# Gathering expert rows four tiles ahead in place of three

**Profile.** The page is one execution under the profiler, slowest core; times in us unless marked ns, Lnnn a source line. Parts: engine busy times, 40 slices in busy tenths (PEclk is TensorE's granted clock), DMA queues, the critical chain, the costliest instruction groups (busy, mean ns, idle before and its releaser), DMA issues.

```text
span 933.1 us, 17914 instructions
## 1 busy us (share of the span) xinstructions
PE 762.4 (82%) x5188; PEld 335.5 (36%) x5189; DVE 540.2 (58%) x1199; ACT 535.0 (57%) x705; POOL 490.0 (53%) x384
## 2 busy tenths in 40 slices
PE   5679999999999999999999958624988778887800
PEld 2311222222222222222222206523877667776700
DVE  5586776777777677767776217694333233333357
ACT  4616877878787777877787675422323233333315
POOL 3653646455554645455464605055656566676562
PEclk8957999999999999999999988555999899999955
DMA  5733652222222232222222123200111111112144
GB/s 177 241 106 125 239 167 63 77 71 64 73 61 74 58 80 65 67 71 63 74 58 68 30 64 101 64 0 23 42 42 45 42 42 42 42 48 39 38 143 135
DMA packets 56124, 72.85 MB, mean 78 GB/s; under 512 B 14010, under 2 KB 37050, under 8 KB 55706
## 3 DMA queue, kind: packets, MB, share of 16 engines
q1 hardware_dynamic: 50106, 60.48, 22.7%
q0 software_dynamic: 5120, 10.50, 4.3%
q10 hardware_dynamic: 864, 1.45, 0.5%
HBM read 36.77 MB, written 18.58 MB: 59 GB/s over the span
## 4 chain that ended last, share of the span: by engine, by line
PE 57%; DVE 14%; issue 9%; DMA 9%; POOL 5%; ACT 3%; SPq 2%; DVEq 0%; ACTq 0%; POOLq 0%
PE bank L483 14%; PE bank L505 12%; PE bank L509 10%; PE bank L628 7%; DVE neg_max L1016 6%; DMA v_all<-first_norm,arena 5%; PE bank L641 4%; PE bank L421 4%; POOL v_all L903 3%; PE bank L429 2%; DVE wgate L1236 2%; POOL expert_rows L920 2%; DVE arena L1167 1%; PE bank L613 1%; ACT arena L768 1%
## 5 line engine op out<-in xcount | busy, mean ns | idle before, releaser
L1016 DVE TENSOR_REDUCE neg_max<-bank 128x1 f32<-128x512 f32 x512 | 324.2, 684 | 138.9 <-PE bank L421 130.9
L736 ACT ACTIVATE arena<-bank 128x1024 f32<-128x1024 f32 x256 | 262.3, 1025 | 123.2 <-PE bank L509 120.0
L421 PE MATMUL bank<-arena 48*128 48x512 bf16 x512 | 183.5, 401 | 8.4 <-DVE neg_max L1016 3.3
L847 POOL TENSOR_TENSOR l_buf<-e_buf,l_buf 128x1024 f32<-128x1024 f32 x32 | 75.3, 2354 | 203.7 <-ACT e_buf L701 203.7
L505 PE MATMUL bank<-mask,fold 128*64 128x512 f16 x1024 | 161.1, 395 | 1.7 <-DMA arena<-m_parts 1.7
L509 PE MATMUL bank<-arena 50*128 50x512 bf16 x512 | 155.8, 385 | 0.0
L628 PE MATMUL bank<-e_buf,arena 128*128 128x256 f16 x960 | 124.1, 282 | 20.6 <-DVE e_buf L1201 10.5
L483 PE MATMUL bank<-arena,v_cur 128*9 128x512 f32 x1024 | 133.9, 594 | 4.8 <-ACT o_sb L749 1.2
L1207 DVE SCALAR_TENSOR_TENSOR mask<-bank,mask 128x512 f32<-128x512 f32 x80 | 55.3, 691 | 132.6 <-ACT mask L801 132.6
L920 POOL DMA_INDIRECT expert_rows<-l_buf,arena x80 | 79.2, 990 | 69.8 <-ACT l_buf L793 51.1
L628 PEld LDWEIGHTS bank<-e_buf,arena 128*128 x960 | 94.0, 101 | 40.0 <-issue 27.2
(11 more groups left out here) (178 smaller groups left out, 735.0 us busy)
## 6 DMA issues: line engine op xcount, KB each, us to landing
mask<-arena SPq DMA_DIRECT2D x128, 128.0 KB, 2.3
arena<-qk_parts SPq DMA_DIRECT2D x62, 96.0 KB
wup<-expert_rows SPq DMA_DIRECT2D x16, 256.0 KB, 3.2
arena<-qk_parts SPq DMA_DIRECT2D x62, 64.0 KB
qk_parts<-arena SPq DMA_DIRECT2D x4, 768.0 KB, 4.0
qk_parts<-wup SPq DMA_DIRECT2D x4, 768.0 KB, 5.9
head_outputs<-o_sb SPq DMA_DIRECT2D x128, 18.0 KB
arena<-qk_parts SPq DMA_DIRECT2D x66, 32.0 KB
```

The costliest lines, as they stand in the source:

```text
L421: mm(sm[c % 2], qs[r][0:MROW, b * L + c * P:b * L + (c + 1) * P], ks[r][0:MROW, b * L:(b + 1) * L], start=True, stop=True).then_inc(S["sm_ ...
L736: A(probs[kc][:, half * 1024:(half + 1) * 1024], st[half][:], ACT.Exp, scale=TPMS).then_inc(S["exp_done"], 1)
L847: nc.gpsimd.tensor_tensor(l_buf[:], e_buf[par][:], l_buf[:], ALU.subtract).then_inc(S["mask_sub"], 1)
L1016: V.tensor_reduce(neg_max[:, r, c16:c16 + 1], sm[c16 % 2], AX.X, ALU.max, negate=True).then_inc(S["sm_done"], 1)
```

**Starting point.**

| what | value |
|---|---|
| median of 3 runs | 939.83 us (937.56 to 941.09) |
| profiled execution | 934.91 us, span 933.1 us |
| PE busy | 762.4 us (82%) |
| DVE busy | 540.2 us (58%) |
| ACT busy | 535.0 us (57%) |
| POOL busy | 490.0 us (53%) |
| POOL gathers (L903) | x80, 977 ns each |
| POOL scatters (L920) | x80, 990 ns each |
| chain that ended last: DMA of gathered rows | 5% |
| the same: POOL gathers / scatters | 3% / 2% |

**Computes.**

```python
# x: (8, 512, 128); T = 4096 tokens of 128
x = layernorm(x + attention(x))           # 16 heads, with a position mask
logits = x @ wg.T + bg                    # 8 experts
vals, idx = top_k(logits, 2); weights = softmax(logits masked to the top 2)
for e in range(8):
    g = x @ Wgate[e].T                    # 128 -> 512
    u = x @ Wup[e].T
    h = g * sigmoid(g) * u
    out = out + h @ Wdown[e].T * weights[:, e:e+1]
x = layernorm(x + out)
```

**Modification.** The constant AHEAD becomes 4. The number of slots, XR, stays 4, so the gather of tile i+4 in step i goes into the slot of tile i.

```diff
 XR = 4
-AHEAD = 3
+AHEAD = 4
```

**Effect.** The kernel now needs 4.3% less time.

The changed kernel takes 897.88 us (897.24 to 899.51, 4 runs) against 938.69 us before (934.56 to 941.09, 4 runs): ratio 0.9572, 95% interval 0.9534 to 0.961, so 40.8 us less. The profiled executions differ by 35.4 us in span (933.1 to 897.7); the profile of before was taken in one of its shorter runs. The last scatter starts at 853.58 us, against 889.02 us before: also 35.4 us. So in the profiles the whole difference lies ahead of the last scatter, and the part behind it is unchanged.

The account below looks back on a forecast made before the run. A loop through POOL over two tiles was taken to bound the kernel, with POOL's 5.2 us per tile next. Waits of 18.7 and 9.3 us, together 28 us, less a little given back, made 24 us: 916 us, range 907 to 928.

Parts of the forecast that it names:

- The main cause: Expert stage: a POOL loop of copy, scatter, gather, landing and transpose, some 11 us over two tiles, holds TensorE.
- nothing is added: Expert stage: AHEAD = 4 adds no work; the slot is free, POOL keeps four indirect DMAs per tile, 5.2 us.
- the feared way to about 950 us: Rival: gather before scatter delays scatters, result buffers free late, DVE's wait holds up the tile; about 950 us; slower 0.04.
- the pace after the change: Expert stage: some 34 late tiles go from 6.14 to 5.3 to 5.5 us, giving 22 to 29 us.
- POOL's limit: Expert stage: four indirect DMAs at 1.29 us each, 5.2 us per tile, are the next limit, under today's 6.14.
- irregular stalls: Expert stage: with POOL's 5.2 us they give a little of the gain back, so 24 us was taken.
- TensorE's own pace: Expert stage: TensorE is busy for only 40.96 / 8.14 = 5.0 us of each tile's 6.14 us.
- The sum of waits, 28 us: Expert stage: removed are TensorE's gather waits, 18.7 us, and the gate matmul's waits for late rows' split, 9.3 us.

**Why the prediction was right in its direction and cause, and too small in its size.**

**The main cause, and it was predicted.** POOL issues, strictly in order, both the gathers that bring a tile's rows in and the scatters that wait for a tile's result. In the kernel before, TensorE, ScalarE and POOL therefore formed a loop: the transposes of tile i+1 lead to the result copy of tile i-1, this releases POOL's scatter of tile i-1, behind it stands the gather of tile i+3, and the transposes of tile i+3 wait for its landing. It closes over two tiles and took in its shortest steady turns 790.77 - 779.67 = 11.1 us, and 12 us on average (6.03 us per tile). With the gather of tile i+4 in the same place the loop closes over three tiles, is no longer the longest path, and a tile takes 5.06 us: 37 x 0.97 = 35.9 us, which covers the whole difference between the profiles (35.4 us). That it is the gather's place in POOL's order is shown by the kernel with four tiles ahead but the gather behind the scatter: 939.82 us, nothing gained (ratio 1.0022, 1.0000 to 1.0044). That the loop's length over its number of tiles sets the floor is shown from both sides: with two tiles ahead it closes over one tile and the kernel takes 1212.13 us, nearly every transpose waiting; with three ahead and one POOL instruction of 1.29 us taken out of the loop the shortest turns fall from 11.10 to 9.80 us, and the kernel takes 900.64 us against 936.84 us.

**That nothing is added was right.** The slot for tile i+4 is that of tile i, whose transposes were done: VectorE's two copies of row numbers and POOL's four DMAs keep their number and length. The scatters do come later for the gather in front of them, and nobody waits for them: the feared way to about 950 us, through result slots that come free late, shows nowhere in the waits.

**The step that failed: the pace after the change.** The prediction let a late tile go from 6.14 to 5.3 to 5.5 us, as POOL's limit of 5.2 us with irregular stalls on top; that made 22 to 29 us, of which it took 24 us. Measured: 6.03 to 5.06 us per tile, 35.9 us by the profiles and 40.8 us by the medians. The term for the pace after the change was 0.2 to 0.4 us per tile too long. Three things lie behind it.

1. TensorE's own pace was read from its busy time, 40.96 us over 8.14 tiles, as 5.0 us per tile, which left next to nothing below POOL's 5.2 us. The timeline of before already had it shorter: where the gathers are in time, one tile's transposes follow another's after 4.62 us.

```profile
652.37 0.38 PE L613 MATMUL bank<-cpack,v_all 128*128 128x128 f32 x2
...
656.99 0.38 PE L613 MATMUL bank<-cpack,v_all 128*128 128x128 f32 x2
```

A late one costs more than its wait:

```profile
779.67 0.43 PE L613 MATMUL bank<-cpack,v_all 128*128 128x128 f32 x2 [0.93 <-DMA v_all<-first_norm,arena]
780.67 1.48 PE L628 MATMUL bank<-e_buf,arena 128*128 128x256 f16 x12 [0.57 <-issue]
...
785.08 0.38 PE L613 MATMUL bank<-cpack,v_all 128*128 128x128 f32 x2
```

The blocks overlap, so a tile is read from starts, and not from durations or the gap to the next transposes: 780.67 to 785.08 is 4.41 us, and the transposes that are in time add about 0.21 us. The 5.4 us from 779.67 to 785.08 hold another 0.8 us that a late transpose costs behind its own wait. After the change TensorE's pace with gathers in time was 4.63 us, with every fourth tile about 1 us longer; with POOL's load lightened by one gather of two the mean was 4.85 us.

2. POOL's limit was found (5.2 us per tile; measured 5.15 us), and then irregular stalls were added on top. POOL itself had hardly any: from the first scatter at 656.38 us to the last gather at 835.78 us its indirect DMAs follow each other every 1.29 us, 139 times. And this limit does not bind the mean: ten DMAs are out before the first scatter, and behind the last gather stand only scatters that no tile waits for. So the tiles ran at 5.06 us, under POOL's 5.15. The stalls were in the kernel before, and the extra tile of lead took them out. In its chain of work that ended last stand 16 landings of gathers in this stage; ten took 2.48 to 2.59 us and six took 3.84 to 4.23 us, as these two (start, us):

```profile
724.85 4.05 DMA v_all<-first_norm,arena
...
739.11 2.50 DMA v_all<-first_norm,arena
```

The six held up the loop by about 9 us together. That is half of what the mean of 6.03 us per tile lies above the loop's floor of 5.55 us (37 x 0.48 = 17.8 us). Why a landing is late was not tried. In the changed kernel TensorE, being faster than POOL, used up its lead, and then one landing was late (4.32 us, from 742.59 us):

```profile
740.75 0.38 PE L613 MATMUL bank<-cpack,v_all 128*128 128x128 f32 x2
...
747.04 0.43 PE L613 MATMUL bank<-cpack,v_all 128*128 128x128 f32 x2 [1.45 <-DMA v_all<-first_norm,arena]
748.81 2.74 PE L628 MATMUL bank<-e_buf,arena 128*128 128x256 f16 x12 [1.34 <-DVE e_buf L1201]
...
756.04 0.38 PE L613 MATMUL bank<-cpack,v_all 128*128 128x128 f32 x2
```

Two tiles took 15.3 us (timeline of TensorE in the changed kernel), about 6 us over pace. With four tiles ahead and one gather per tile POOL needs 3.87 us per tile, and the kernel took 887.50 us without such a stall.

3. The sum of waits, 28 us, left terms out. Over the whole stage TensorE's waits for gathers fell by 17.7 us (27.4 to 9.7) and those for the split rows by 9.2 us (10.5 to 1.3), as predicted; but its gate matmuls also stood for 7.4 us "for nothing that the profile shows", and that fell to 0.3 us, while waits that the profile puts down to the hidden values h rose from 2.7 to 8.2 us. TensorE's busy time in the stage fell by 7.8 us as well (202.16 us in the window from 640 to 889 us before, 194.34 us in that from 640 to 855 us after), with the same matmuls. 17.7 + 9.2 + 7.1 - 5.5 + 7.8 = 36.3 us. Of the 7.8 us, 2.8 are shorter blocks: the busy times of the three groups of matmuls (L628, L641, L613) sum to 226.7 us before and 223.9 us after. The other 5.0 us are blocks that overlap more when none is late.

One thing adds to the loop when it is late: TensorE's clock. In the kernel before, after waits of 0.92 and 1.31 us, this gate block starts at 743.48 and takes 2.67 us in place of 1.48 (timeline and window of the kernel before):

```profile
743.48 2.67 PE L628 MATMUL bank<-e_buf,arena 128*128 128x256 f16 x12 [1.31 <-DVE e_buf L1201]
...
743.50:747.30 3.80, 3.80 (x20) 3.12 (x21) 0.31 (x1) 0.60 (x1) 1.43 (x2) 0.55 0.13 35
```

The granted clock is 0.55 there and 1.00 where nothing is late: 1.2 in place of 2.4 GHz for most of the stretch. Behind the first tiles, where both kernels have it, it happened three times in the profile before and once after, so it is a small part of the gain. Where every tile is late it is large: with two tiles ahead the gate block behind the long wait took 2.74 us in nearly every tile, and this is most of the step from the 190 us expected to the 275 us measured: in a turn there that begins at 917.16 us the way from transposes to result copy took 5.46 us in place of 3.41, with a granted clock of 0.50 from 917.1 to 922.0 us; that is 2.05 of the 13.44 - 11.1 = 2.34 us by which a tile missed the estimate. The Trainium skill, "TensorE: Matmul & The Clock Gate", Part 1, names two states of the clock gate, 1.2 and 2.4 GHz, and says that it goes by how busy the engine has lately been. The traces agree: the granted clock is 0.50 behind the idle times with two tiles ahead, and 1.00 from 690 to 740 us in the changed kernel, where TensorE is busy for 47.80 of 50 us.

**What to carry to other kernels.**

An engine that issues both prefetches and the stores that wait for results in one order closes a loop through the results: its length divided by the number of tiles it spans is a floor on the time per tile, though the engine is idle for part of it. On top of the floor every late landing is paid in full, so one tile more of lead can bring more than the floor says. Read the loop from one late consumer back (here 11.1 us over two tiles), and look for the order of issue that spans one tile more before looking at engine loads. For the new pace take the next floor as it stands, each one from starts in a stretch without waits (POOL 5.15 us, TensorE 4.85 us), and add no allowance on top of them; the next gain here would be fewer POOL DMAs per tile, worth 10.4 us by the kernel that left out one of four, with some 2.5 us of it before the third tile.

**What the hardware showed that was not expected.**

An indirect DMA of 128 rows of 512 bytes holds POOL for 0.96 to 1.00 us and the next starts 0.30 us behind it, 1.29 us in all, 139 times in a row in the changed kernel. A gather's data mostly landed 2.5 us after the issue, and now and then 3.8 to 4.3 us after it. The Trainium skill, "DMA: Bandwidth & Descriptors", section "SWDGE vs HWDGE vs iDMA", says that for DMAs issued from GpSimd a core of that engine computes the descriptors in software; the traces agree in that POOL is busy for every DMA that it issues, 38.13 of 50 us with four per tile and 30.77 us with three (690 to 740 us). It was POOL, not the 16 DMA engines (busy share 0.18), that was full.

Nearly every fourth tile of TensorE is about 1 us longer (mostly 5.62 to 5.70 us against 4.62) in the changed kernel and in the one with four tiles ahead and a single gather. Four tiles are one pass of the loop of instructions. The timeline places the time: the transposes that open the pass are on schedule (769.92 us), and the gate block behind them starts at 771.18 us, 1.26 us later in place of 0.22. The profile puts the idle time down to VectorE's h, but the instruction of VectorE that it names (L1207) had ended at 770.55 us. The first step of a pass reads two expert numbers where the other three steps read one; whether that takes the time was not tried.
